# The last sum and LayerNorm of a decoder: eight accumulator banks opened early, or two banks used in turn

### What is the reference?

```python
gates = softmax(xf @ router_w)                  # 14 routed experts, top 2 of each token
routed_out = einsum('end,ne->nd', routed, masked)
shared = vmap(ffn)(rms_w_s, w1_s, w2_s).sum(0)  # 2 shared experts
x = _layernorm(x + (routed_out + shared).reshape(B, T, D))
```

### What does the change do?

The opening matmul of each group moves from a loop of its own ahead of the wait for the gathered rows into `sum_up`, behind that wait. `p_sum` has two banks, used in turn, in place of eight; from the third group on TensorE waits until ScalarE has written the group two before. `shift` and `rstd` get two slots in place of eight and `minus_mean` one, with waits on GpSimd that guard them.

```diff
--- before.py
+++ after.py
@@ -2368,9 +2368,9 @@
         w2_now = sb("w2_now", [P, AHEAD, HC, D])
         hidden = sb("hidden", [P, AHEAD, HC * P])
         y_out = sb("y_out", [P, SLOTS_IN, D])
-        shift = sb("shift", [P, GROUPS, GT])
-        minus_mean = sb("minus_mean", [P, GROUPS, GT])
-        rstd = sb("rstd", [P, GROUPS, GT])
+        shift = sb("shift", [P, 2, GT])
+        minus_mean = sb("minus_mean", [P, GT])
+        rstd = sb("rstd", [P, 2, GT])
         b = [bank(f"p{k}") for k in range(8)]
         p_r = b[0][:, 0:TILES * ROUTED].rearrange("p (t e) -> p t e", e=ROUTED)
         p_x = (b[1], b[2])
@@ -2378,7 +2378,7 @@
         p_h = (b[5], b[6])
         p_o = (b[7], b[0])
         p_y = (b[7], b[3])
-        p_sum = (b[4], b[0], b[1], b[2], b[5], b[6], b[7], b[3])
+        p_sum = (b[1], b[2])
 
         tail = NormTail(nc, GT, lambda n, shape: sb(n, shape), lambda n: Signal(nc, "ex_" + n, 1))
         ready = sem("ready")
@@ -2470,16 +2470,20 @@
                     .then_inc(y_sent[s], 16)
             for g in range(GROUPS):
                 pool.wait_ge(tail.aggregated.sem, tail.aggregated.now(g, 1))
-                nc.gpsimd.tensor_tensor(minus_mean[:, g, :], W["zeros"][:, 0:GT], tail.moments[:, :, 0], ALU.subtract)\
+                if g:
+                    pool.wait_ge(shift_ready, g)
+                nc.gpsimd.tensor_tensor(minus_mean[:, :], W["zeros"][:, 0:GT], tail.moments[:, :, 0], ALU.subtract)\
                     .then_inc(negated, 1)
                 nc.gpsimd.tensor_tensor(tail.var_eps[:, :], tail.moments[:, :, 1], W["ln_eps"][:, 0:GT], ALU.add)\
                     .then_inc(tail.floored.sem, 1)
+                if g >= 2:
+                    pool.wait_ge(written, g - 1)
                 pool.wait_ge(tail.floored.sem, tail.floored.now(g, 1))
-                nc.gpsimd.tensor_tensor(rstd[:, g, :], tail.var_eps[:, :], W["minus_half"][:, 0:GT], ALU.pow)\
+                nc.gpsimd.tensor_tensor(rstd[:, g % 2, :], tail.var_eps[:, :], W["minus_half"][:, 0:GT], ALU.pow)\
                     .then_inc(tail.rooted.sem, 1)
                 pool.wait_ge(tail.rooted.sem, g + 1)
                 pool.wait_ge(negated, g + 1)
-                nc.gpsimd.tensor_tensor(shift[:, g, :], minus_mean[:, g, :], rstd[:, g, :], ALU.mult)\
+                nc.gpsimd.tensor_tensor(shift[:, g % 2, :], minus_mean[:, :], rstd[:, g % 2, :], ALU.mult)\
                     .then_inc(shift_ready, 1)
 
         @block.tensor
@@ -2556,13 +2560,13 @@
                                      start=(c == 0), stop=(c == HC - 1))
                 last.then_inc(y_done, 1)
 
-            def begin_sum(g):
-                pe.matmul(p_sum[g][:, :], W["ident"], group(g), start=True, stop=False)
-
             def sum_up(g):
                 pe.wait_ge(back_landed[g], 16)
-                pe.matmul(p_sum[g][:, :], W["ident"], back[:, g * GT:(g + 1) * GT, 0, :], start=False, stop=False)
-                pe.matmul(p_sum[g][:, :], W["ident"], back[:, g * GT:(g + 1) * GT, 1, :], start=False, stop=True)\
+                if g >= 2:
+                    pe.wait_ge(written, g - 1)
+                pe.matmul(p_sum[g % 2][:, :], W["ident"], group(g), start=True, stop=False)
+                pe.matmul(p_sum[g % 2][:, :], W["ident"], back[:, g * GT:(g + 1) * GT, 0, :], start=False, stop=False)
+                pe.matmul(p_sum[g % 2][:, :], W["ident"], back[:, g * GT:(g + 1) * GT, 1, :], start=False, stop=True)\
                     .then_inc(summed, 1)
 
             turn_raw(0)
@@ -2593,12 +2597,6 @@
                 down(k)
                 if k + 2 < SLOT_TILES:
                     up(k + 2)
-            pe.wait_ge(x_ready, SLOT_TILES)
-            pe.wait_ge(h_ready, SLOT_TILES)
-            for g in range(GROUPS):
-                if g == GROUPS - 2:
-                    pe.wait_ge(y_ready, SLOT_TILES)
-                begin_sum(g)
             for g in range(GROUPS):
                 sum_up(g)
 
@@ -2677,8 +2675,8 @@
             for g in range(GROUPS):
                 act.wait_ge(shift_ready, g + 1)
                 for j in range(GT):
-                    last = nc.scalar.activation(X[:, g * GT + j, :], p_sum[g][:, j * D:(j + 1) * D], ACT.Identity,
-                                                bias=shift[:, g, j:j + 1], scale=rstd[:, g, j:j + 1])
+                    last = nc.scalar.activation(X[:, g * GT + j, :], p_sum[g % 2][:, j * D:(j + 1) * D], ACT.Identity,
+                                                bias=shift[:, g % 2, j:j + 1], scale=rstd[:, g % 2, j:j + 1])
                 last.then_inc(written, 1)
 
         @block.vector
@@ -2810,7 +2808,7 @@
                 dve.wait_ge(summed, g + 1)
                 dve.wait_ge(tail.aggregated.sem, tail.aggregated.before(g, 1))
                 for j in range(GT):
-                    last = nc.vector.bn_stats(tail.stats[:, j, :], p_sum[g][:, j * D:(j + 1) * D])
+                    last = nc.vector.bn_stats(tail.stats[:, j, :], p_sum[g % 2][:, j * D:(j + 1) * D])
                 last.then_inc(tail.counted.sem, 1)
                 dve.wait_ge(tail.counted.sem, tail.counted.now(g, 1))
                 dve.wait_ge(tail.floored.sem, tail.floored.before(g, 1))
```

### What does the profiler show before the change?

How to read it: one execution, slowest core, us unless ns; L and a number is a source line. 1 busy time by engine, 2 the same in 40 slices (tenths; PEclk the granted TensorE clock), 3 DMA queues, 4 the chain that set the end, 5 groups by cost and what they waited for, 6 DMA issues and landing times. The chain is left out here.

```text
span 1405.2 us, 30892 instructions
## 1 busy us (share of the span) xinstructions
PE 1157.9 (82%) x10000; PEld 822.8 (59%) x10031; DVE 876.6 (62%) x2229; ACT 854.8 (61%) x1860; POOL 601.4 (43%) x815
## 2 busy tenths in 40 slices
PE   2677769998799999999999899886788768918984
PEld 1444547676555555555655566665677665618861
DVE  3677558787666666666565577776888736016742
ACT  2677546666577777777776565653777736305643
POOL 2444435444322222222222344443556524775774
PEclk9798899999999999999999999998998957968997
DMA  9900000000000000000000000000000000114335
GB/s 307 107 10 4 1 12 13 15 11 8 1 1 0 0 0 0 0 0 0 0 0 0 5 1 0 0 4 9 12 15 11 8 1 16 52 54 103 105 84 185
DMA packets 55540, 40.59 MB, mean 29 GB/s; under 512 B 14432, under 2 KB 50016, under 8 KB 55344
## 3 DMA queue, kind: packets, MB, share of 16 engines
q1 hardware_dynamic: 50096, 27.42, 9.4%
q0 software_dynamic: 4512, 9.32, 2.1%
q10 hardware_dynamic: 864, 3.02, 0.6%
HBM read 23.21 MB, written 16.53 MB: 28 GB/s over the span
## 5 line engine op out<-in xcount | busy, mean ns | idle before, releaser
L1212 ACT ACTIVATE sm_hidden<-sm_p_h 128x1024 f32<-128x1024 f32 x128 | 124.3, 1023 | 105.1 <-PE sm_p_h L1305 103.4
L1315 PE MATMUL sm_p_g<-sm_hidden,sm_combine_t 128*64 128x512 f32 x512 | 124.1, 605 | 1.1 <-ACT sm_hidden L1212 1.1
L923 DVE TENSOR_REDUCE at_neg_max<-at_p_s 128x16 f32<-128x1024 f32 x64 | 78.3, 1224 | 40.4 <-PE at_p_s L767 40.3
L2467 POOL DMA_INDIRECT results<-ex_y_out,ex_x_in x77 | 75.6, 982 | 32.4 <-issue 18.0
L696 POOL TENSOR_TENSOR at_centred<-at_tail_total,at_tail_moments 128x256 f32<-128x256 f32 x32 | 19.6, 613 | 162.0 <-DVE at_tail_moments L110 162.0
L1118 POOL TENSOR_TENSOR sm_rnorm<-sm_floor_ssq,minus_half 128x1 f32<-128x1 f32 x32 | 17.6, 549 | 154.2 <-DVE sm_floor_ssq L1392 154.2
L929 DVE TENSOR_TENSOR at_shifted<-at_p_s,at_neg_max 128x1024 f32<-128x1024 f32 x64 | 78.4, 1225 | 6.7
L883 ACT ACTIVATE at_probs_t<-at_p_pt 128x512 f32<-128x512 f32 x128 | 69.5, 594 | 21.5 <-PE at_p_pt L778 20.8
L679 POOL TENSOR_TENSOR at_spread_k<-at_k_t,pack 128x1024 f32<-128x1024 f32 x32 | 60.6, 1893 | 47.4 <-ACT at_k_t L858 47.4
L767 PE MATMUL at_p_s<-at_spread_k,at_spread_q 64*128 64x256 f32 x512 | 75.0, 413 | 0.0
L2459 POOL DMA_INDIRECT sorted_rows<-ex_rows,ex_place x64 | 62.6, 978 | 25.6 <-issue 19.2
(11 more groups left out here) (333 smaller groups left out, 3448.4 us busy)
## 6 DMA issues: line engine op xcount, KB each, us to landing
ex_x_in<-sorted_rows SPq DMA_DIRECT2D x77, 65.0 KB, 1.9
sorted_rows<-zeros SPq DMA_DIRECT2D x1, 4966.5 KB, 40.6
ew<-w SPq DMA_DIRECT2D x1, 2048.0 KB, 13.1
at_c_in<-ctx SPq DMA_DIRECT2D x16, 128.0 KB
cr_c_in<-ctx SPq DMA_DIRECT2D x16, 128.0 KB, 2.1
ex_rows<-results SPq DMA_DIRECT2D x4, 512.0 KB, 8.1
ex_rows<-results ACTq DMA_DIRECT2D x4, 512.0 KB, 8.4
out<-X SPq DMA_DIRECT2D x8, 256.0 KB, 2.3
```

The costliest lines, as they stand in the source:

```text
L923: nc.vector.tensor_reduce(neg_max[:, p, :], p_s[p][:, :, :, :, :].rearrange("p h b j k -> p (h b j) k"), AX_X, ALU.max, negate=True).then_ ...
L1212: nc.scalar.activation(hidden[:, c, :, :].rearrange("p b h -> p (b h)"), p_h[c % 2][:, :, :].rearrange("p b h -> p (b h)"), ACT.Gelu).then ...
L1315: last = pe.matmul(p_g[rows(b), :], combine_t[:, par, c, rows(b)], hidden[:, c, b, :], start=(c == 0), stop=(c == C - 1))
L2467: nc.gpsimd.indirect_dma_start(out=results, out_offset=bass.IndirectOffsetOnAxis(ap=x_in[:, s, D + 1:D + 2].bitcast(I32), axis=0), in_=y_o ...
```

### How long did it take before?

| what | value |
|---|---|
| time, median of 3 runs | 1406.58 us (1405.79 to 1407.05) |
| the profiled execution: time, span | 1407.05 us, 1405.2 us |
| busy share of the span: PE, DVE, ACT, POOL | 82%, 62%, 61%, 43% |
| TensorE's mean granted clock | 0.927 of full speed |
| chain that ended last: `ex_rstd` L2478, `results` L2467 | 1% each |

### Did it help?

The kernel now needs 1.4% more time.

The changed kernel took 1425.07 us (median of 4 runs, 1423.46 to 1430.59) against 1406.66 us. The ratio is 1.0139, with a 95% interval of 1.0111 to 1.0167: 19.5 us slower by the ratio, 16 to 23 us by its interval. The profiled execution is not among these four: it took 1421.98 us, its span is 1420.1 us, and the mean granted clock 0.925.

What follows compares the result with a forecast made beforehand. TensorE's wait for a written bank was to bound the tail: first group written at 1388.1, three 7.5 us cycles to 1410.6, group 7 at 1413.2, 14.0 us behind 1399.18; hence 1420.6 us, range 1417.5 to 1425.5.

Steps and rivals of the forecast that it cites:

- the opening passes were free before, and are not now: After the expert loop: 7.03 us of opening passes, hidden under GpSimd's scatters, move to where nothing hides them, two per group.
- two banks are too few: In the tail: group g cannot start before group g-2 is written; 7.5 us for two groups, previously 1.7 us apart.
- The strongest counter-case: Tail: two banks suffice, GpSimd paces, only 0.9 us shows, 1407.5 us; chances 0.02 faster, 0.03 within 0.2%.
- The size of a bank's cycle: In the tail: 4.74 us from last pass to write, six passes 2.64, about 0.1 handing over: 7.5 us.
- The first group: Start of the tail: four passes from 1379.01 to 1382.49, two more add 0.9 us, written at 1388.1.
- So I expect the higher clock to stay: TensorE's idle gaps of about 2.3 us per cycle: granted clock stays 1.00, as in an idle stretch of that length.
- the way to its upper end: In the gaps of the cycles: if the clock falls, first passes run at half speed, up to 2.6 us more a cycle.

Runs made afterwards that it cites:

- second profile: The changed kernel without any edit, run again on the chip of the kernel with filled pauses: 1425.76 us (median of 6), ratio 1.0126 against 1407.62 us.

### Why the kernel became slower, and where the prediction missed

The main cause is the accumulation of each group behind the return of one of only two banks, together with the opening matmul in front of every group. In the trace the stretch from TensorE's first pass on the gathered rows to the last write grew from 20.17 to 37.58 us; I call that stretch the tail. With eight banks again and the opening matmul left late it was 28.41 us; so about 8 us are the opening passes in the open (1.1 us of it the late clock of the first group), and about 9 us are the bank wait with the clock lost around its pauses (1.7 us here). The bank wait alone, added to the kernel before with its opening passes still early, made the tail 34.91 us in an execution that lost the clock in two of its three cycles; by the cycle that kept the clock it would be 30.2. With three banks in turn and the opening matmul late the tail was 27.45 us, and TensorE waited for no bank.

- **That the opening passes were free before, and are not now: right.** They had run for 7.03 us while GpSimd still scattered the last results of the experts. With eight banks and the opening matmul late, seven groups took 18.19 us, 2.60 each, where the kernel before took 11.95 us, 1.71 each.
- **That two banks are too few, with TensorE behind ScalarE's write from the third group on: right.** TensorE waited three times for the write, and the trace has no wait of GpSimd for its narrowed slots. The strongest counter-case, that GpSimd paces the groups, the wait is never last and only 0.9 us shows, fell.
- **The size of a bank's cycle, from ScalarE's write of one group in the bank to its write of the next: nearly right.** It was put at 7.5 us; it measured 7.69 to 7.70 us where the clock stayed. The six passes after a pause take 2.81 us (1386.87 to 1388.66 + 1.02) and not 2.64, and the hand-over is 0.15 us. Three cycles: 0.6 us.
- **The first group: too short.** Its two more passes were put at the higher clock, 0.9 us in all. In the changed kernel's first profile all its passes ran at 0.50 of full speed (1.2 GHz), and its write ended 10.22 us after the first pass, 1.1 us later than forecast. In the second profile it was 9.47 us. With TensorE kept at work ahead of it, 7.58 us.
- **"So I expect the higher clock to stay": the step that failed.** It was read from two microseconds of idleness of TensorE in which the granted clock was still 1.00. One such stretch is no guide. In the changed kernel's own long idle stretch, from 1358.00 on, the clock still read 1.00 from 1361 to 1362 us, and yet it was lost around pauses of about 2 us: in one profile in the third cycle, 9.39 us in place of 7.7, in another in the first and the third, 9.30 and 9.22. With four passes of no use in each pause the clock stayed at 1.00 and the cycles at 7.70, 7.70 and 7.69; with eight banks or three, and so no pause, it stayed at 1.00 too. The prediction had named this as the way to its upper end, but gave it no weight in the likeliest case.

The prediction's sum was 14.0 us of tail and 1420.6 us of time, with a range of 1417.5 to 1425.5; the profile has 17.4 us (18.3 in the second), of which the late clock of the first group, the longer cycle and the fall make up 1.1 + 0.6 + 1.7 = 3.4. The median, 1425.07 us, lies just inside the end of the range; the ratio puts the time at 1426.2, just past it. What the ratio shows beyond the tail, 19.5 against 17.4 us, is within its interval, 16 to 23 us, and isn't explained further: executions differ by some microseconds ahead of the tail.

The Trainium skill, "TensorE: Matmul & The Clock Gate", section "A second HAM failure mode: psum-queue depth-cycling", tells of a kernel in which TensorE, cycling through PSUM banks, idles a little between groups of matmuls, and its clock swings between the two levels. The traces here agree: levels of 0.50 and 1.00 only, but for stretches that straddle a change, and a fall in three of the six cycles of the two profiles. By that rule one would have put a fall into the sum rather than into the margin.

On the wait itself, the Trainium skill, "PSUM — Partial Sum Buffer", section "PSUM bank collisions raise a hardware error", says to guard PSUM with semaphores by bank and quadrant of partitions, or more simply by bank, and not by address. No run here goes without such a guard; what the traces show is the price of waiting for a bank's return, 7.7 us for two groups with two banks, and that a third bank takes the price away.

### What carries over to other kernels?

Count the return of a buffer as a chain of its own: the producer's passes plus all that happens until the last reader is done (here 2.8 + 4.7 + 0.15 = 7.7 us), against the producer's time for as many groups as there are buffers (2.6 us a group: two 5.2 us, three 7.8 us). That division tells how many banks are needed, and one more than two was enough here. A matmul that needs nothing from a late load belongs ahead of the wait for it, and an added wait that makes TensorE pause is to be priced with a loss of its clock, not only with the pause.

### What did the runs show of the hardware that I had not expected?

- Pauses alike in length had different ends. In the changed kernel TensorE idled 1.94, 2.00 and 2.00 us before its third, fifth and seventh group; the granted clock stayed after the first two and fell after the third. There the fall came when TensorE was already at work again: in both profiles of the changed kernel the clock still read 1.00 in the first 0.7 to 1.0 us after the pause, and then about 0.50. With the bank wait alone one fall came within the pause: the clock read 0.88 from 1401.0 to 1403.6 us and 0.50 in the first passes after it. A fall cost 1.5 to 1.7 us in a cycle of the changed kernel.
- The rise is as variable: after a long idle time the first group was written 9.42 to 10.22 us after its first pass in the five profiles that have six passes there and no work ahead of them, two of them of the same kernel (10.22 and 9.47).
